# First stage of a graph network: x over more transfer engines, statistics inside the sort, normalization on ScalarE, a node's last products behind the next node's first batches

## The diff under test

x, src and the rows written out are moved in two transfers each, of 112 and 13 rows. The mask has a tile of its own, where it lay in xT. The statistics of x stand between the scan and the prefix. ScalarE normalizes, as x times rstd plus shift. Groups 0 to 4 are transposed while the sort goes on; only the other five have two front batches each. Each node has seven batches (4 and 3), and every second batch has its slots made by ScalarE. The xgT product, the low half of tab, the nd products and the copy of their sum come behind the next node's first batches.

```diff
-    NODE = ((3, 2, 2), (3, 2, 2), ... (2, 1, 1), (2, 1, 1))
+    EARLY = G // 2
+    NODE = ((4, 3),) * G
...
-        mask = xT[0:EP, :, :, :].rearrange(...)...
+        mask = sb("mask", [EP, G, EC], BF16)
...
         def on_act(b):
-            return b % 5 in (1, 3, 4)
+            return b % 2 == 1
...
# sync
-            sp.dma_start(keep["x"][:, :, :], a["x"].rearrange("(g p) d -> p g d", p=NG)).then_inc(x_in, 16)
+            for p in (slice(0, 112), slice(112, NG)):
+                sp.dma_start(keep["x"][p, :, :], x_by_group[p, :, :]).then_inc(x_in, 16)
...
# vector
             dve.tensor_copy(small[:, 0, :], rank[:, :, EC - 1]).then_inc(totals, 1)
+            dve.wait_ge(x_in, 32)
+            for t in range(G):
+                ins = dve.bn_stats(stats[:, t, :], keep["x"][:, t, :])
+            link(ins)
+            for t in range(G):
+                ins = dve.bn_aggr(mv[:, t, :], stats[:, t, :])
+            ins.then_inc(var_done, 1)
             dve.wait_ge(prefixed, 1)
...
+            dve.wait_ge(std_done, 1)
+            link(dve.reciprocal(rstd[:, :], std[:, :]))
+            dve.scalar_tensor_tensor(shift[:, :], mv[:, :, 0], -1.0, rstd[:, :], ALU.mult, ALU.mult).then_inc(norm_ready, 1)
...
             link(ins)
+            norms(0)
             link(dve.tensor_tensor(rank[:, 0:5, :], rank[:, 0:5, :], rank[:, 5:10, :], ALU.add))
+            norms(1)
...
+            norms(2)
...
+            norms(3)
...
-            for t in range(G):
-                dve.tensor_scalar(keep["acc"][:, t, :], keep["x"][:, t, :], mv[:, t, 0:1], rstd[:, t:t + 1],
-                                  ALU.subtract, ALU.mult).then_inc(xn_ready, 1)
...
-            for t in range(G):
-                batches(front_batches(t))
+            norms(EARLY - 1)
+            for t in range(EARLY, G):
+                batches(front_batches(t - EARLY))
                 norms(t)
...
-            def node(t):
-                batches(node_batches(t, 0))
-                batches(node_batches(t, 1))
-                (low half of tab, then xgT)
-                batches(node_batches(t, 2))
+            def finish(t):
+                (xgT, then low half of tab)
             for t in range(G):
-                node(t)
+                first = node_batches(t, 0)
+                batches(first[0:2])
+                if t > 0:
+                    finish(t - 1)
+                batches(first[2:])
+                batches(node_batches(t, 1))
+            finish(G - 1)
...
# scalar
-            act.wait_ge(parts_ready, 1)
+            act.wait_ge(norm_ready, 1)
+            def normed(t):
+                act.activation(keep["acc"][:, t, :], keep["x"][:, t, :], ACT.Identity, scale=rstd[:, t:t + 1],
+                               bias=shift[:, t:t + 1]).then_inc(xn_ready, 1)
+            for t in range(3):
+                normed(t)
             for t in range(G):
                 turned(t)
-                batches(front_batches(t))
+                if t + 3 < G:
+                    normed(t + 3)
+                if t == EARLY:
+                    act.wait_ge(parts_ready, 1)
+                if t >= EARLY:
+                    batches(front_batches(t - EARLY))
...
                 batches(node_batches(t, 0))
+                if t > 0:
+                    summed(t - 1)
                 act.wait_ge(pre_ps, t + 1)
...
-                batches(node_batches(t, 2))
+            def summed(t):
                 act.wait_ge(nd_ps, t + 1)
                 act.wait_ge(x_added, t + 1)
                 act.activation(keep["acc"][:, t, :], ps_nd[:, :, :]..., ACT.Copy).then_inc(acc_ready, 1)
...
# tensor, in node(t)
                 (p0 and g1 products)
+                batches(node_batches(t, 0))
+                if t > 0:
+                    last(t - 1)
                 (pre products)
-                batches(node_batches(t, 0))
                 (g2 products)
                 batches(node_batches(t, 1))
-                batches(node_batches(t, 2))
+            def last(t):
                 (nd products)
```

More of the change, by code:

```diff
@@ L73, in prepare @@
     FRONT = 2
-    NODE = ((3, 2, 2), (3, 2, 2), (3, 2, 2), (3, 2, 2), (3, 2, 2), (2, 2, 2), (2, 2, 2), (2, 2, 1), (2, 1, 1), (2, 1, 1))
+    EARLY = G // 2
+    NODE = ((4, 3),) * G
     HALF = EC // 2
@@ L112, in prepare @@
         rstd = sb("rstd", [NG, G])
+        shift = sb("shift", [NG, G])
         eps_t = sb("eps_t", [NG, 1])
@@ L127, in prepare @@
         xT = sb("xT", [128, G, 4, NG])
-        mask = xT[0:EP, :, :, :].rearrange("p g c n -> p (g c n)")[:, 0:G * EC].rearrange("p (g c) -> p g c", g=G)
+        mask = sb("mask", [EP, G, EC], BF16)
         sq = [sb(f"sq{k}", [128, 3, NG]) for k in range(2)]
@@ L160, in prepare @@
         xn_ready = sem("xn_ready")
+        norm_ready = sem("norm_ready")
         split_hi = sem("split_hi")
@@ L189, in prepare @@
         row_pre = sem("row_pre")
+        sum_out = sem("sum_out")
         row_out = [sem(f"row_out{k}") for k in range(2)]
@@ L196, in node_batches @@
         def node_batches(t, part):
-            first = G * FRONT + sum(sum(n) for n in NODE[:t]) + sum(NODE[t][:part])
+            first = (G - EARLY) * FRONT + sum(sum(n) for n in NODE[:t]) + sum(NODE[t][:part])
             return range(first, first + NODE[t][part])
         def on_act(b):
-            return b % 5 in (1, 3, 4)
+            return b % 2 == 1
         def act_batches(n):
@@ L207, in _, with sums_out @@
         def _(sp):
-            sp.dma_start(a_int[:, :], a["src"].rearrange("(p c) -> p c", p=EP)).then_inc(a_in, 16)
-            sp.dma_start(keep["x"][:, :, :], a["x"].rearrange("(g p) d -> p g d", p=NG)).then_inc(x_in, 16)
+            edges_by_row = a["src"].rearrange("(p c) -> p c", p=EP)
+            for p in (slice(0, 112), slice(112, EP)):
+                sp.dma_start(a_int[p, :], edges_by_row[p, :]).then_inc(a_in, 16)
+            x_by_group = a["x"].rearrange("(g p) d -> p g d", p=NG)
+            for p in (slice(0, 112), slice(112, NG)):
+                sp.dma_start(keep["x"][p, :, :], x_by_group[p, :, :]).then_inc(x_in, 16)
+            def sums_out(t):
+                sp.wait_ge(acc_ready, t + 1)
+                for p in (slice(0, 112), slice(112, NG)):
+                    sp.dma_start(scratch["rows"][t * NG:(t + 1) * NG, :][p, 3 * MUL:ROW], keep["acc"][p, t, :]
+                                 ).then_inc(sum_out, 16)
             for t in range(G):
                 rows = scratch["rows"][t * NG:(t + 1) * NG, :]
+                parts = (slice(0, 112), slice(112, NG))
                 sp.wait_ge(row_pre, t + 1)
-                sp.dma_start(rows[:, 0:3 * MUL], brow[t % 2][:, :]).then_inc(row_out[t % 2], 16)
-                sp.wait_ge(acc_ready, t + 1)
-                sp.dma_start(rows[:, 3 * MUL:ROW], keep["acc"][:, t, :]).then_inc(row_out[t % 2], 16)
+                for p in parts:
+                    sp.dma_start(rows[p, 0:3 * MUL], brow[t % 2][p, :]).then_inc(row_out[t % 2], 16)
+                if t > 0:
+                    sums_out(t - 1)
+            sums_out(G - 1)
             for k in range(2):
                 sp.wait_ge(row_out[k], 32 * (G // 2))
+            sp.wait_ge(sum_out, 32 * G)
         @block.gpsimd
@@ L255, in link, with norms @@
                 dve.wait_ge(dve_step, done[0])
-            dve.wait_ge(a_in, 16)
+            def norms(t):
+                dve.wait_ge(sq_ready, t + 1)
+                wait(dve, n1_sum, t)
+                dve.tensor_tensor(n1a[:, :], sq[t % 2][:, 0, :], sq[t % 2][:, 1, :], ALU.add).then_inc(sq_sum, 1)
+                dve.wait_ge(sq_sum, t + 1)
+                dve.tensor_tensor(n1s[:, t, :], n1a[:, :], sq[t % 2][:, 2, :], ALU.add).then_inc(n1_sum, 1)
+            dve.wait_ge(a_in, 32)
             link(dve.tensor_copy(a_f[:, :], a_int[:, :]))
@@ L294, in _ @@
             dve.wait_ge(parts_ready, 1)
-            dve.wait_ge(x_in, 16)
-            for t in range(G):
-                ins = dve.bn_stats(stats[:, t, :], keep["x"][:, t, :])
-            link(ins)
-            for t in range(G):
[L301 to L306, removed]
-                dve.tensor_scalar(keep["acc"][:, t, :], keep["x"][:, t, :], mv[:, t, 0:1], rstd[:, t:t + 1],
-                                  ALU.subtract, ALU.mult).then_inc(xn_ready, 1)
             def batch(b):
@@ L355, in _ @@
             link(dve.tensor_tensor(keep["w2"][:, 1, :], w2_raw[:, :], keep["w2"][:, 0, :].bitcast(F32), ALU.subtract))
-            def node(t):
-                batches(node_batches(t, 0))
-                batches(node_batches(t, 1))
-                dve.wait_ge(row_pre, t + 1)
-                dve.tensor_tensor(keep["tab"][:, t, 1, :], ps_pre[t % 2][:, :, :].rearrange("p a b -> p (a b)"),
-                                  keep["tab"][:, t, 0, :].bitcast(F32), ALU.subtract).then_inc(tab_done, 1)
+            def finish(t):
                 dve.wait_ge(g_ready, 2 * t + 2)
@@ L366, in node @@
                                   ALU.mult).then_inc(xg_ready, 1)
```

(9 more changed lines are left out.)

## The computation

```python
x = x + gnn(_layernorm(x), edge_attr_4, edge_attr_32, [src, dst], ...)
...
# in gnn, per node (x is the normalized x; x0: 128 columns, x1: 128 x 3)
pre = irrep_linear(x, W_pre0, b_pre0, W_pre1)
n1 = jnp.sqrt(jnp.sum(x1 * x1, axis=-1) / 3.0)
g = silu(concatenate([x0, n1], -1) @ W_g1 + b_g1) @ W_g2 + b_g2
xg = merge_irreps(g[:, :MUL], x1 * g[:, MUL:, None])
x = irrep_linear(xg, W_nd0, b_nd0, W_nd1)
# then per edge: features from pre and x of its two nodes, summed by node
...
x = x + ffn(_layernorm(x))        # 8 experts, top 2
```

## Baseline

| | before |
|---|---|
| median of 3 runs | 2123.22 us (2121.28 to 2124.3) |
| profiled execution, its own time | 2122.78 us |
| its span | 2121.1 us |
| granted TensorE clock, mean over the span | 0.937 |
| PE / DVE / ACT busy over the span | 1903.0 / 1646.5 / 1489.4 us |
| 110 to 130 us: PE / DVE / ACT busy of 20 us, clock | 15.03 / 13.59 / 16.33 us, 0.78 |
| 150 to 170 us: PE / DVE / ACT busy of 20 us, clock | 14.15 / 12.24 / 16.36 us, 0.80 |

### Profiler output for the unedited kernel

One profiled execution on the slowest core, in us unless ns is written; L12 is line 12 of the kernel. 1 busy time (PEld: TensorE's weight loads), 2 busy tenths in 40 slices (PEclk: granted clock), 3 DMA queues, 4 the chain that ended last, 5 costly groups with the idle time before them and its releaser, 6 DMA issues. The chain is left out here.

```text
span 2121.1 us, 40882 instructions
## 1 busy us (share of the span) xinstructions
PE 1903.0 (90%) x11045; PEld 1429.4 (67%) x11045; DVE 1646.5 (78%) x3950; ACT 1489.4 (70%) x4149; POOL 1052.7 (50%) x1076
## 2 busy tenths in 40 slices
PE   1777799999999999999999999979269999999990
PEld 1555566666666666666666666648268888988880
DVE  8964599999999999999999999974244445444532
ACT  2986699999999999999999999951044445444530
POOL 0000788888888888888888888730400000000004
PEclk9888799999999999999999999985579999999995
DMA  2011545545454545454555455412365677666744
GB/s 74 15 33 42 168 149 156 152 154 157 150 159 149 160 148 161 149 160 150 157 153 155 154 154 156 150 61 103 78 249 209 243 258 249 207 241 249 252 156 150
DMA packets 126007, 332.43 MB, mean 157 GB/s; under 512 B 23084, under 2 KB 72553, under 8 KB 125785
## 3 DMA queue, kind: packets, MB, share of 16 engines
q0 software_dynamic: 46144, 169.09, 25.7%
q1 hardware_dynamic: 73111, 152.49, 21.2%
q10 hardware_dynamic: 6530, 8.25, 1.1%
HBM read 282.16 MB, written 26.32 MB: 145 GB/s over the span
## 5 line engine op out<-in xcount | busy, mean ns | idle before, releaser
L625 POOL DMA_INDIRECT rec<-in_rec,ids x332 | 346.0, 1042 | 101.1 <-DVE feat L745 94.5
L636 POOL DMA_INDIRECT rows<-node_rows,rec x332 | 321.9, 970 | 78.1 <-issue 77.5
L916 PE MATMUL ps_sum<-feat,oh 128*125 128x512 f32 x664 | 342.3, 597 | 6.1 <-DVE w L737 6.1
L645 POOL TENSOR_TENSOR v<-rows,w 128x384 f32<-128x384 f32 x332 | 328.2, 1016 | 30.9 <-DVE w L681 28.2
L805 ACT ACTIVATE term<-rows,rec 128x128 f32<-128x128 f32 x996 | 323.7, 392 | 0.0
L1360 POOL DMA_INDIRECT acc<-y_slots,slot x20 | 24.9, 1246 | 542.8 <-ACTq L1275 537.0
L745 DVE SCALAR_TENSOR_TENSOR feat<-feat,rec,v 128x128 f32<-128x128 f32 x996 | 286.9, 339 | 0.1
L1517 PE MATMUL ps_h<-xT,w 128*128 128x256 f32 x1920 | 252.1, 288 | 4.2 <-DVE w L1446 4.2
L1517 PEld LDWEIGHTS ps_h<-xT,w 128*128 128x128 f32 x1920 | 241.3, 192 | 17.9 <-issue 13.4
L904 PE MATMUL ps_f<-w,z 64*128 64x512 f32 x664 | 241.7, 443 | 2.2 <-issue 1.9
L907 PE MATMUL ps_s<-w,z 64*128 64x512 f32 x664 | 241.7, 443 | 0.0
(11 more groups left out here) (259 smaller groups left out, 4375.1 us busy)
## 6 DMA issues: line engine op xcount, KB each, us to landing
raw<-in_wc SPq DMA_DIRECT2D x136, 769.0 KB, 4.5
q0s<-tab SPq DMA_DIRECT2D x166, 125.0 KB
x_slots<-zero_slots SPq DMA_DIRECT2D x9, 768.0 KB, 8.9
rec<-in_rec,ids POOLq DMA_INDIRECT x332, 3.5
rows<-node_rows,rec POOLq DMA_INDIRECT x332, 4.5
xs_tile<-x_slots SPq DMA_DIRECT2D x10, 512.0 KB
y_slots<-y ACTq DMA_DIRECT2D x10, 512.0 KB, 2.7
x<-in_x SPq DMA_DIRECT2D x1, 2500.0 KB
```

Source lines behind the costliest of these rows:

```text
L625: pool.indirect_dma_start(out=rec[s % R][:, t, 0:REC], out_offset=None, in_=a["rec"], in_offset=bass.IndirectOffsetOnAxis(ap=keep["ids"][: ...
L636: pool.indirect_dma_start(out=rows[k][:, t, :], out_offset=None, in_=scratch["rows"], in_offset=bass.IndirectOffsetOnAxis(ap=rec[s % R][:, ...
L645: pool.tensor_tensor(v3[:, t, :, :], rows[k][:, t, 4 * MUL:ROW].rearrange("p (m u) -> p m u", m=3), w[:, t, MUL:2 * MUL].unsqueeze(1).to_b ...
L916: pe.matmul(ps_sum[:, :], oh[c][:, t, :], feat[:, t, 0:4 * MUL], start=(t == 0), stop=False)
```

## On the chip

The edit saved 1.0% of the run time.

The changed kernel takes 2101.47 us (median of four runs, 2100.51 to 2105.46) against 2122.78 us before: ratio 0.9899, 95% interval 0.9887 to 0.9912. It is 21.3 us faster.

The account below looks back on a forecast made before the run. It took VectorE's stops for ScalarE's ps_pre eviction, behind a serial head, to bound the first stage. At best 35.6 us, less perhaps 3 and 15 to 16 us of waits, left about 16 us: 2107 us, between 2096 and 2117.

Parts of the forecast that it names:

- the gain reaches the end: First stage, ending at 208.16 us: nothing of the edge stage starts before it, so what the first stage gains should reach the end.
- the order helps: Nodes: finishing a node's products behind two batches of the next lets VectorE go on, removing up to 38.1 us of waits.
- all 38.1 us: Nodes: VectorE's nine long waits for ScalarE's eviction of ps_pre, ahead of the low half of tab, counted fully as gain.
- the split was booked as a cost: Slot batches: VectorE makes 40 instead of 32, costing 8.2 us; ScalarE loses 16.7 us of work, not in the sum.
- 5.7 us from the head: Serial head before the batches: normalization of 4.65 us and wait for x of 1.09 us removed from VectorE.
- the 15 to 16 us taken off for ScalarE's waits in the nodes: Ten nodes: ScalarE waits for the last products of the node before, then ps_pre; 1.5 us each, subtracted from the gain.
- The 3 us taken off for VectorE's wait for the square sums: Last sort steps: square sums wait for a ScalarE, TensorE, ScalarE chain with one PSUM buffer, perhaps 3 us lost.
- 35.6: First stage: best possible gain in us, 38.1 + 4.65 + 1.09 - 8.2, before the expected waits are taken off.
- The rival that did not come: Nodes: TensorE, clock near 0.8, paces each at over 15 us; about 2135 us; chance of slower 0.05.

## Review

### Why the prediction was right on the time and partly wrong on its cause

The forecast was 2107 us, between 2096 and 2117, and faster; measured were 2101.5 us.

**The main cause.** Two pieces of the change give the gain, in nearly equal parts: the new split of the slots (ScalarE makes 40 of 80 batches, not 48) and the new order inside a node (its last products behind the next node's first batches). With the split alone the kernel took 2111.7 us, with the order alone 2114.3 us, with both and the old head 2103.5 us, against 2123.6 to 2123.7 us before. Taken out of the full change, the order costs 12.9 us and the split 14.4 us. Both relieve ScalarE, the busiest engine of the stage before: from 40 us to the stage's end the split takes 15.3 us of its work, of which 5.3 us come back as idle time, and the order takes 9.0 us of its idle time. That the split helps although VectorE gets 7.1 us more work shows that VectorE's amount of work was not the limit. What the order shortens is ScalarE's waits for TensorE's products in the nodes, from 19.9 to 10.4 us with the order alone.

**Right: the gain reaches the end.** The edge stage started 22.06 us earlier and the kernel was 21.3 us faster.

**Right that the order helps, wrong on how much and how.** The prediction credited it with all 38.1 us that VectorE waited ahead of the low half of tab; the order alone was worth 9.3 us. In those 38.1 us VectorE waited for a ScalarE that was at work or itself waiting for TensorE. With the order alone VectorE still waited 30.5 us, now ahead of xgT for gT; with the split alone the old stop shrank to 21.8 us. This is the step that failed: the wait was read as a matter of order alone, where 16.3 us of it went with ScalarE's amount of work.

**Wrong: the split was booked as a cost.** The prediction worked out both sides, 8.2 us more for VectorE and 16.7 us less for ScalarE, and put only the 8.2 us into its sum. Measured was a gain of 12.0 us by the split alone. VectorE had room to carry more: in the kernel before it waited 48.1 us before it read the ids (the rows 38.1, 4.7, 1.8, 1.2, 1.1, 0.6, 0.4 and 0.2 us added), 25.7 us after.

**Wrong: 5.7 us from the head.** The removed normalization (4.65 us) and the wait for x (1.09 us) stood in the sum as gains. The wait for x grew to 3.08 us. The normalization became 7.9 us on ScalarE, eight of its ten instructions ahead of the first batch; from 40 us on ScalarE worked 124.1 us with the new head and 125.4 us without it. With only the order and the split changed the kernel took 2103.5 us against 2101.5 us, at ratios of 0.9895 and 0.9899 to the kernel before, so no gain of the new head and its transfers is shown. In the traces the ids are even read 0.5 us earlier without it; the changed kernel is ahead only behind the last copy of acc, where the edge stage follows after 2.8 us instead of 5.2 us.

**Wrong: the 15 to 16 us taken off for ScalarE's waits in the nodes.** The size was met, but it was no new cost: ScalarE waits 16.6 us there for TensorE's products after the change (10.7 for ps_pre, 5.3 for nd, 0.6 for g2), and it had waited 19.9 us before (11.3 for nd, 6.8 for g1, 1.8 for g2). The 3 us taken off for VectorE's wait for the square sums between the last sort steps did not come either: it did not wait for them there, and all its waits for them in the stage come to 2.2 us, before 1.8 us.

**Luck in the sum.** A gain counted too high, one booked as a cost and costs that weren't new cancelled out; that the time came out 5.5 us from the forecast is luck. The working is loose too: 35.6 less 3 and 15 to 16 us leaves 16.6 to 17.6, not about 16, and 1.5 us for each of the two waits in a node would be 30 us over ten nodes; 15 to 16 counts one.

**The rival that did not come.** The change would have ended slower if TensorE, with a clock near 0.8, had paced each node at over 15 us. The nodes run at 12.7 us each (from the first copy into p0T at 59.7 us to the tenth at 174.0 us, nine intervals) with seven batches in every one, and the granted clock over the stretch was 0.90, before 0.84.

**What x needed.** With x in one transfer again the changed kernel took 2113.2 us, 11.7 us more, about the 10.5 us by which VectorE waits longer for x. While x moved in 125 rows, the trace shows 0.34 of 16 DMA engines' time and 124 GB/s from 20 to 25 us, 0.28 of it on the queue of x. With 112 and 13 rows it shows 1.08 and 276 GB/s from 5 to 10 us, 0.84 of it on that queue and the rest weight loads; the kernel before has 0.76 and 173 GB/s in the same stretch. The Trainium skill, in "DMA: Bandwidth & Descriptors", section "Why a DMA increments its semaphore by 16 and not by 1", states that a transfer runs on the largest number of engines, up to 16, that divides the slowest dimension of both of its access patterns: by that 5 for 125 rows and 16 for 112. The trace agrees: 5/16 is 0.31, and the queue of x took 0.28.

What stays open: the parts of the new head (earlier transposes, ten front batches for twenty, ScalarE's normalization) were not tried one by one, so some of them may help and others cost. TensorE's clock moved along: from 40 us to the stage's end it was granted 0.84 before, 0.89 with the split alone, 0.90 with the order alone and 0.93 with both, and its busy time for the same 736 matmuls fell from 128.1 to 120.2, 117.3 and 113.5 us. No run holds the clock, so part of either gain may be the clock's. It does not set ScalarE's waits by itself: with the split alone and with the order alone, at 0.89 and 0.90, they are 23.4 and 10.4 us. After the change VectorE (123.2 us) and ScalarE (124.1 of 146 us) are equally busy; which of them limits the stage now was not tried.

### What to carry to other kernels

A long wait of one engine on another need not be worth its length: ask whether the engine waited for is late because of the order of its program or because of the amount of its work, and add up its busy and idle time over the stage before crediting a reordering. When work moves between two engines, book both sides, and let the engine that paces the stage decide the sign; a run with the move alone shows it. Putting work earlier in a stage also moves its inputs' deadline: here the statistics moved by 10 us needed x 10 us earlier.

### What was not expected of the hardware

The DMA engines of the changed kernel stay busy while their rate falls to a third, before x has landed. DMA share and rate, the last two columns, in the kernel after:

```profile
5.00:10.00 5.00, 0.00 (x0) 0.00 (x0) 4.83 (x17) 0.00 (x0) 0.20 (x1) 1.00 1.08 276
10.00:15.00 5.00, 0.00 (x0) 0.00 (x0) 5.00 (x9) 1.18 (x1) 0.00 (x0) 1.00 1.12 266
15.00:20.00 5.00, 0.98 (x4) 0.91 (x4) 1.88 (x5) 0.10 (x1) 0.00 (x0) 1.00 1.05 95
```

and while x moves in the kernel before, nearly alone:

```profile
20.00:25.00 5.00, 0.00 (x0) 0.00 (x0) 4.97 (x9) 0.00 (x0) 0.00 (x0) 1.00 0.34 124
```

From 15 to 20 us the engines are shown as busy as in the 10 us ahead of it, but they moved 95 GB/s, about a third of the rate there. VectorE's wait of 3.08 us for x lies in this stretch. The queues tell what moved (q1 carries x and src, q10 the weight loads that ScalarE issued; packets, MB, share of 16 engines' time), first from 5 to 10 us, then from 15 to 20 us:

```profile
q1 hardware_dynamic: 542, 1.11, 83.5%
q10 hardware_dynamic: 391, 0.27, 24.2%
```

```profile
DMA packets 1461, 0.47 MB, mean 95 GB/s; under 512 B 1281, under 2 KB 1282, under 8 KB 1461
...
q10 hardware_dynamic: 1388, 0.35, 81.8%
q1 hardware_dynamic: 73, 0.12, 23.2%
```

From 15 to 20 us the engines' time goes to small packets of the weight loads, 1281 of 1461 packets under 512 B, and only 0.12 MB of x and src is left. That these small loads hold up the last of x is not shown: no run moves them behind x.
